# A diagonal ConvLSTM layer on one core: normalising the next block in three shares, one piece of each between cell update and h, and four stage buffers

### What does this kernel compute?

```python
def _L0_conv_ref(x, w_is, b_is, w_ss, b_ss):       # x: 16 x 128 x 64 x 64, float32
    B, C, H, W = x.shape
    xs = skew(x)                                    # row i shifted right by i: 127 diagonals
    i_s = jnp.einsum('oi,bihw->bohw', w_is, xs) + b_is[None, :, None, None]

    def step(carry, ist):
        h, c = carry
        h_shift = jnp.pad(h, ((0, 0), (0, 0), (1, 0)))[:, :, :-1]
        s_s = jnp.einsum('oi,bih->boh', w_ss[:, :, 0], h_shift) + jnp.einsum('oi,bih->boh', w_ss[:, :, 1], h) + b_ss[None, :, None]
        gates = ist + s_s
        ofi = jax.nn.sigmoid(gates[:, :3 * C])
        o, f, ig = (ofi[:, :C], ofi[:, C:2 * C], ofi[:, 2 * C:])
        g = jnp.tanh(gates[:, 3 * C:])
        c_new = f * c + ig * g
        h_new = o * jnp.tanh(c_new)
        return ((h_new, c_new), h_new)
...
x = x + _L0_conv_ref(_gn(x), ...)                   # _gn: group norm, 32 groups of 4 channels, no affine part
```

### What does the change do?

A wide block is normalised in three shares of 3, 3 and 2 images instead of two of 4; a narrow block (at most 16 rows) in two shares of 4 instead of one of 8. The first instruction of each share, one image of a wide block or the subtraction of the mean of a narrow one, stands between the step's cell update and its h; the rest stays behind the h. The stage ring has four buffers, the fourth being the space of two of chain 1's three x buffers; the order of chain 1's x buffers is turned so that its first block uses the third one. The first chunk of chain 1's statistics likewise stands between cell update and h of the first unit. A number of switches are added whose values here leave the rest as it was (no statistics on ScalarE, no store moved ahead, the same order of units).

```diff
-STAGES = 3
+STAGES = 4
 XBUF = 3
 HBUF = 2
 LEAD = 1
+STORED_EARLY = {}
+CLOSE = 1
+WAIT = 0
+SCALAR_STATS = ()
...
+def narrow(k):
+    return BLOCKS[k][3] <= NARROW
+
+
 def shares(k):
 
-    return 1 if k == 0 or BLOCKS[k][3] <= NARROW else 2
+    if k == 0:
+        return 1
+    return 2 if narrow(k) else 3
 
 
 def shares_to(k):
@@ -108,13 +124,19 @@
 
     if k + 1 == NBLK or i >= shares(k + 1):
         return None
-    each = B // shares(k + 1)
-    return i, i * each, each
+    bounds = [-(-B * part // shares(k + 1)) for part in range(shares(k + 1) + 1)]
+    return i, bounds[i], bounds[i + 1] - bounds[i]
...
+        def image_ap(m, start, size):
+
+            j = m % STAGES
+            whole = stage[:, j] if j < STAGES - 1 else x_raw[:, 1, 0:2].rearrange("p k n -> p (k n)")
+            return whole[:, start:start + size]
+
+        def x_buffer(c, k):
+
+            return (k + 2 * c) % XBUF
...
             def load_image(m):
                 if m >= STAGES:
-                    sp.wait_ge(s_stage_read, CHUNKS * (m - STAGES + 1))
+                    sp.wait_ge(s_stage_read[m % STAGES], CHUNKS * (m // STAGES))
                 for part in range(PIECES):
                     cols = slice(part * (H * W // PIECES), (part + 1) * (H * W // PIECES))
-                    sp.dma_start(stage[:, m % STAGES, cols], x[m, :, cols]).then_inc(s_stage[m % STAGES][part], 16)
+                    sp.dma_start(image_ap(m, cols.start, H * W // PIECES), x[m, :, cols]).then_inc(s_stage[m % STAGES][part], 16)
 
             def load(c, k):
                 n = OFFSET[k + 1] - OFFSET[k]
-                j = k % XBUF
+                j = x_buffer(c, k)
+                if c == 1 and j < 2 and k < XBUF:
+                    sp.wait_ge(s_stage_read[STAGES - 1], CHUNKS * (NB // STAGES))
                 if k >= XBUF:
                     sp.wait_ge(s_store[c][j], 16 * (k // XBUF))
                 sp.dma_start(x_raw[:, c, j, 0:n], x_diag[c, :, OFFSET[k]:OFFSET[k + 1]]).then_inc(s_x[c][j], 16)
...
+            def chunk_stats(n):
+
+                turn, part = divmod(n, CHUNKS)
+                m = VECTOR_STATS[turn]
+                read = s_stage_read[m % STAGES]
+                if part == 0 and turn >= 2:
+                    dve.wait_ge(s_moments, turn - 1)
+                if part % (CHUNKS // PIECES) == 0:
+                    dve.wait_ge(s_stage[m % STAGES][part // (CHUNKS // PIECES)], 16 * (m // STAGES + 1))
+                nc.vector.bn_stats(stats[:, turn % 2, part, :],
+                                   image_ap(m, part * SUB, SUB)).then_inc(read, 1)
+                if part + 1 == CHUNKS:
+                    dve.wait_ge(read, CHUNKS * (m // STAGES + 1))
+                    nc.vector.bn_aggr(moments[:, m, :],
+                                      stats[:, turn % 2].rearrange("p n k -> p (n k)")).then_inc(s_moments, 1)
...
-            def normalise(c, k, first, count):
-                src = block_ap(x_raw[:, c, k % XBUF], k)
-                dst = block_ap(x_norm[:, c], k)
+            def images_of(c, k, first, count):
+                return (block_ap(buf, k)[:, :, :, first:first + count] for buf in (x_raw[:, c, x_buffer(c, k)], x_norm[:, c]))
+
+            def each(c, k, v, first, count):
+
                 _, steps, _, rows = BLOCKS[k]
-                dve.wait_ge(s_x[c][k % XBUF], 16 * (k // XBUF + 1))
-                if rows <= NARROW:
-                    src, dst = (v[:, :, :, first:first + count] for v in (src, dst))
-                    m = slice(c * B + first, c * B + first + count)
-                    each = lambda v: v[:, m].unsqueeze(1).unsqueeze(1).to_broadcast([P, steps, rows, count])
-                    nc.vector.tensor_tensor(dst, src, each(mean), ALU.subtract).then_inc(s_centred[c], 1)
+                v = v[:, c * B + first:c * B + first + count]
+                return v.unsqueeze(1).unsqueeze(1).to_broadcast([P, steps, rows, count])
+
+            def normalise_first(c, k, part, first, count):
+
+                dve.wait_ge(s_x[c][x_buffer(c, k)], 16 * (k // XBUF + 1))
+                if narrow(k):
+                    src, dst = images_of(c, k, first, count)
+                    nc.vector.tensor_tensor(dst, src, each(c, k, mean, first, count), ALU.subtract).then_inc(
+                        s_centred[c], 1)
                     centred[c] += 1
+                else:
+                    normalise_image(c, k, first)
+
+            def normalise_rest(c, k, part, first, count):
+                if narrow(k):
+                    _, dst = images_of(c, k, first, count)
                     dve.wait_ge(s_centred[c], centred[c])
-                    nc.vector.tensor_tensor(dst, dst, each(rstd), ALU.mult).then_inc(s_norm[c], 1)
+                    nc.vector.tensor_tensor(dst, dst, each(c, k, rstd, first, count), ALU.mult).then_inc(s_norm[c], 1)
                     return
-                for b in range(first, first + count):
-                    m = c * B + b
-                    last = nc.vector.tensor_scalar(dst[:, :, :, b], src[:, :, :, b], mean[:, m:m + 1],
-                                                   rstd[:, m:m + 1], ALU.subtract, ALU.mult)
+                for b in range(first + 1, first + count):
+                    last = normalise_image(c, k, b)
                 last.then_inc(s_norm[c], 1)
+
+            def normalise_image(c, k, b):
+                src, dst = images_of(c, k, b, 1)
+                m = c * B + b
+                return nc.vector.tensor_scalar(dst, src, mean[:, m:m + 1], rstd[:, m:m + 1], ALU.subtract, ALU.mult)
...
             for u, (c, t) in enumerate(UNITS):
                 if (c, t) == (1, 0):
                     start(1)
+                chunks = range(early + late * u // LEAD, early + late * (u + 1) // LEAD) if u < LEAD else range(0)
+                k, i = place(t)
+                share = share_at(k, i)
                 cell_update(u, c, t)
+                for n in chunks[:1]:
+                    chunk_stats(n)
+                if share:
+                    normalise_first(c, k + 1, *share)
                 hidden(u, c, t)
                 add_x(c, t)
                 if u > 0:
-                    before, (k, i) = UNITS[u - 1][0], place(UNITS[u - 1][1])
-                    if share_at(k, i):
-                        split_low(before, k + 1, *share_at(k, i))
-                k, i = place(t)
-                if share_at(k, i):
-                    normalise(c, k + 1, *share_at(k, i)[1:])
-                if u < LEAD:
-                    for m in range(B + u * B // LEAD, B + (u + 1) * B // LEAD):
-                        image_stats(m)
+                    before, (kb, ib) = UNITS[u - 1][0], place(UNITS[u - 1][1])
+                    if share_at(kb, ib):
+                        split_low(before, kb + 1, *share_at(kb, ib))
+                if share:
+                    normalise_rest(c, k + 1, *share)
+                for n in chunks[1:]:
+                    chunk_stats(n)
...
```

### Where does the old version spend its time?

One profiled execution on the slowest core, in us unless ns is written; L12 is line 12 of the kernel. 1 busy time (PEld: TensorE's weight loads), 2 busy tenths in 40 slices (PEclk: granted clock), 3 DMA queues, 4 the chain that ended last, 5 costly groups with the idle time before them and its releaser, 6 DMA issues.

```text
span 1198.1 us, 22839 instructions
## 1 busy us (share of the span) xinstructions
PE 1049.5 (88%) x9380; PEld 728.3 (61%) x9380; DVE 987.9 (82%) x2375; ACT 644.5 (54%) x1266; POOL 13.4 (1%) x13
## 2 busy tenths in 40 slices
PE   1003778899999999999999999999999999999886
PEld 0003767888776665555444444555566678898886
DVE  8797888888888888878787778787877888888886
ACT  2001456666665656555554555555566666666654
POOL 3000000000000000000000000000000000000000
PEclk9555999999999999999999999999999999999998
DMA  9982121222212221211111111112111112111110
GB/s 368 408 315 99 54 77 59 67 75 85 90 54 75 87 88 61 100 66 66 66 66 67 66 64 64 60 60 91 57 65 73 56 49 76 67 58 50 53 43 29
DMA packets 28472, 107.14 MB, mean 89 GB/s; under 512 B 4048, under 2 KB 6736, under 8 KB 27344
## 3 DMA queue, kind: packets, MB, share of 16 engines
q1 hardware_dynamic: 28368, 105.69, 24.3%
HBM read 70.06 MB, written 35.62 MB: 88 GB/s over the span
## 4 chain that ended last, share of the span: by engine, by line
PE 59%; DVE 29%; issue 6%; ACT 4%; DMA 1%; SPq 0%; POOLq 0%; POOL 0%; DVEq 0%
PE gate L596 26%; PE gate L582 19%; PE gate L602 7%; PE gate L600 7%; DVE fio L383 4%; DVE x_norm L350 4%; ACT cell_g L487 4%; DVE cell_g L385 4%; DVE h_hi L398 3%; DVE h_lo L405 3%; DVE stats L283 3%; DVE h_out L403 2%; DVE x_lo L357 2%; DVE x_raw L423 2%; DMA bias_in<-in_b_ss 1%
## 5 line engine op out<-in xcount | busy, mean ns | idle before, releaser
L596 PE MATMUL gate<-h_hi,w_t 128*128 128x24 f16 (+31 forms) x4032 | 556.0, 275 | 45.3 <-DVE h_hi L398 25.6
L478 ACT ACTIVATE fio<-gate,bias,down 128x160 f32<-128x160 f32 (+29 forms) x576 | 333.9, 613 | 209.0 <-PE gate L602 207.8
L596 PEld LDWEIGHTS gate<-h_hi,w_t 128*128 128x128 f16 x4032 | 321.0, 98 | 194.7 <-DVE h_hi L398 34.7
L582 PE MATMUL gate<-x_hi,w_t 128*128 128x16 f16 (+32 forms) x2032 | 353.4, 274 | 0.0
L582 PE MATMUL gate<-x_lo,w_t 128*128 128x16 f16 (+32 forms) x1016 | 265.4, 274 | 0.0
L600 PE MATMUL gate<-h_lo,w_t 128*128 128x24 f16 (+31 forms) x1008 | 247.9, 275 | 0.0
L602 PE MATMUL gate<-h_lo,w_t 128*128 128x24 f16 (+31 forms) x1008 | 247.5, 275 | 0.0
L383 DVE TENSOR_TENSOR fio<-fio,cell_g 128x32 f32<-128x32 f32 (+32 forms) x254 | 175.7, 692 | 58.7 <-ACT cell_g L478 53.3
L582 PEld LDWEIGHTS gate<-x_hi,w_t 128*128 128x128 f16 x2032 | 177.6, 98 | 66.9
L487 ACT ACTIVATE cell_g<-cell_g 128x16 f32<-128x16 f32 (+32 forms) x254 | 106.3, 418 | 202.5 <-DVE cell_g L385 201.3
L398 DVE TENSOR_TENSOR h_hi<-fio,cell_g 128x16 f16<-128x16 f32 (+32 forms) x254 | 108.9, 429 | 118.8 <-ACT cell_g L487 118.8
(11 more groups left out here) (57 smaller groups left out, 278.8 us busy)
## 6 DMA issues: line engine op xcount, KB each, us to landing
stage<-in_x SPq DMA_DIRECT2D x64, 512.0 KB, 9.4
x_raw<-in_x_diag SPq DMA_DIRECT2D x4, 1024.0 KB, 4.8
out_diag<-x_raw SPq DMA_DIRECT2D x4, 1024.0 KB, 3.9
x_raw<-in_x_diag SPq DMA_DIRECT2D x4, 960.0 KB, 4.8
out_diag<-x_raw SPq DMA_DIRECT2D x4, 960.0 KB, 4.1
x_raw<-in_x_diag SPq DMA_DIRECT2D x4, 896.0 KB, 4.5
out_diag<-x_raw SPq DMA_DIRECT2D x4, 896.0 KB, 4.2
x_raw<-in_x_diag SPq DMA_DIRECT2D x4, 832.0 KB, 4.4
```

The source lines that it names most:

```text
L478: last = nc.scalar.activation(out, banks[c][g][:, 0:n], func, bias=bias[:, g:g + 1], scale=down[:, 0:1])
L582: last = nc.tensor.matmul(out[g][:, 0:m], w_t[:, l, g, IS, :], moving, start=not small(t) and number == 0, stop=t == 0 and number == 2, sk ...
L596: nc.tensor.matmul(out[g], w_t[:, l, g, part, :], h_hi[:, c, a + shift:a + shift + n], start=False, stop=False, skip_group_check=True)
```

### How long did it take before?

| | us |
|---|---|
| median of 3 runs | 1200.25 |
| lowest and highest | 1199.95, 1200.72 |
| the profiled execution, its own time | 1199.98 |
| its span in the profile | 1198.1 |

### What did the forecast say?

VectorE was taken to bound the statistics, growing and shrinking stages, PE 300 to 1050 us. Gains of 11 and 4 us less 2 us of cost gave net 13 us: 1187 us, range 1178 to 1196.

### What happened to the run time?

The edit saved 1.5% of the run time.

The changed kernel takes 1182.50 us (median of 4 runs, 1182.35 to 1182.54) against 1200.32 us before: a ratio of 0.9851, 95% interval 0.9834 to 0.9868, or 17.8 us less. The gain is 1.5%, clear of the noise but under 2%. The forecast was 1187 us, range 1178 to 1196.

The account below looks back on a forecast made before the run.

Parts of the forecast that it names:

- The fourth stage buffer removes no wait: Statistics: VectorE is busy 19.86 of 20 us with only three buffers, so a fourth removes no wait.
- The wide stage gives nothing: 300 to 1050 us: PE is busy 749.01 of 750 us, so what VectorE saves is worth almost nothing.
- VectorE is full in the growing and shrinking stages, and fills its wait: 110 to 300 and 1050 to 1198 us: one image, about 0.30 us, goes into the tanh wait of 0.35 us.
- the way to a slower kernel that the forecast named: Some 50 steps: piece outlasts the tanh, h_hi comes some 0.1 us later without gain: 1205 us; slower 0.06.
- The sum of the gain: 11 us in the growing stage and 4 us in the shrinking one: 110-300 us: some 45 of 63 steps fill about 0.3 us, 13 us cut to 11; 1050-1198 us: 4 us.
- The cost of the further shares: 2 us: An x_lo and cast more per block and chain, guessed 0.1 us fixed each: 2 us in blocks that matter.

### Why was the forecast right, and where it was wrong by size?

The forecast was 1187 us, 13 us faster; the measured time is 1182.5 us, 17.8 us faster. The mechanism of the gain held; the sizes of both terms, gain and cost, did not. The main cause of the gain is the first piece of each share standing in VectorE's wait for the tanh: with the shares and buffers of the change and the piece moved back behind the h, the kernel took 1208.1 us, so the placing is worth 25.6 us, and with the piece in the wait but the old number of shares it took 1183.25 us, 17.0 of the 17.8 us.

- **The fourth stage buffer removes no wait.** Right. VectorE was busy 19.86 of 20 us in the statistics before and after, and with three buffers the changed kernel took 1181.8 us.
- **The wide stage gives nothing.** Right. PE was busy 749 of 750 us there. Measured by the starts of VectorE's 254 cell updates, the changed kernel was 11.56 us ahead of the kernel before at update 112 and 11.55 us ahead at update 176, with 417 us between them.
- **VectorE is full in the growing and shrinking stages, and fills its wait.** Right. Its wait for the tanh in 110 to 300 us fell from 21.8 to 7.0 us, and in the shrinking stage from 22.4 to 12.1 us. That the place is free was tested by itself: a further, useless piece in every such wait gave VectorE 57.8 us more work, some 21 us of it in these two stages, and the kernel 0.1 us more time. The piece is longer than the forecast said: one image takes 0.37 us by itself, not a quarter of the 1.20 us that four overlapping ones take. Yet it ends with the tanh, and h_hi starts 33 ns behind the tanh's end as before. So the way to a slower kernel that the forecast named, a piece that outlasts the tanh and delays h_hi, doesn't occur here.
- **The sum of the gain: 11 us in the growing stage and 4 us in the shrinking one.** Too small. Some 0.3 us per step was right: up to cell update 80 (367 us) the changed kernel gained 17.7 us on the same shares without the piece in the wait, over 56 steps with a share, 0.32 us each. But the forecast counted 45 such steps to 300 us and cut their 13 us to 11 for want of idle PE time. By 300 us 14.0 us had been gained, the gain went on beyond, and at update 112 (556 us), with PE setting the pace, 15.4 us were left. The larger miss is the shrinking stage: from update 176 (972 us) on the placing brought 10.9 us (6.2 gained against 4.7 lost) over 44 steps with a share, 0.25 us each, and 9.5 us of it after 1050 us, where 4 us had been counted. VectorE's 22.4 us of waiting in that stage said so; the forecast discounted it because PE's idle time was smaller. PE was idle 19 us there, which had room for it. (The two gains make 26.3 us; the changed kernel's profile starts its first update 0.7 us later, hence 25.6.)
- **The cost of the further shares: 2 us.** Too small by 5.8 us. The finer shares with nothing in the wait made the kernel 7.8 us slower. Of that, 4.0 us go away with the runs of three images (with shares of 4, 2 and 2, and nothing in the wait, it took 1204.1 us), and 3.0 us are lost in the last 46 cell updates, in the narrow blocks, whose one share became two. The forecast took the fixed cost of an instruction as the only price. Its 0.1 us was a guess with no row behind it; the traces show more. An x_lo takes 1217 ns for 1024 elements and 683 for 512, a cast 1034 ns for 1024 and 826 for 768, so by estimate about 0.15 and 0.20 us are left at no elements.

That the net came out within 5 us is in part luck: the two misses have opposite signs, a gross gain of 25.6 us instead of 15 and a cost of 7.8 us instead of 2.

That shorter shares by themselves would help is a plausible reading of the 1.37 us that PE waited behind a step with four images, and it fell: finer shares with nothing in the wait lengthen the kernel. VectorE, busy 163 us and waiting 21.8 us for the tanh in the 190 us, had only some 5 us of other idle time to balance. The Trainium skill, Perfetto Trace Analysis, section Optimizing Scalar/DVE Operations, says that breaking up instructions may let work finish sooner where VectorE isn't saturated and causes gaps on other engines, and that "Grouping and performing larger operations can improve throughput if the engine is saturated". The runs agree with the second: this VectorE was saturated in those stages, and breaking up cost 7.8 us. None shows the first.

### What carries over to other kernels?

Where an in-order engine sets the pace and waits a fixed time inside every step for another engine's answer, move a piece of independent work about as long as that wait into it, and price it by the steps in which the engine is the pace; a spare piece that nothing reads shows cheaply whether the place is free. Price the splitting apart from the placing: here the placing was worth 25.6 us and the splitting cost 7.8 us. Before cutting a tile unevenly look up the mean time by shape, since the run length that the cut leaves can cost more than the elements that it saves: with shares of 4, 2 and 2 images instead of 3, 3 and 2 the same change takes 1179.6 us instead of 1182.5. And see that such a group holds one run length only.

### What did the hardware show that was not expected?

- **Runs of three.** With images innermost, eight side by side, x_lo costs (1217 - 683) / 512 = 1.04 ns per element in runs of four and (1307 - 802) / (768 - 432) = 1.50 ns in runs of three; runs of two are as fast as runs of four (686 and 683 ns for 512 elements). The cast on ScalarE of 768 elements goes from 826 to 1344 ns. The Trainium skill, Vector Engine (DVE) Microarchitecture Reference, section 5.2 (Measured stream behaviour on trn2), states 1.0417 ns per column, at which a port streams only while elements come in runs of at least two adjacent 4-byte words that start on an 8-byte boundary. By that rule the third image of a run is a word without a partner, and the trace agrees in direction, with 1.50 ns. The rule doesn't carry over to every instruction here: the normalising of one image, a tensor_scalar that hops over seven numbers after each element, took 518 ns for 256 elements and 369 ns for 96, (518 - 369) / 160 = 0.93 ns per element.
- **The granted clock of an idle PE.** In 70 to 90 us PE ran nothing in either kernel; the granted clock in the rows was 0.50 (1.2 GHz) in the profile before and 1.00 (2.4 GHz) after. Over a whole execution it was 0.954 in one run of the changed kernel and 0.995 in another, with 1182.51 and 1182.54 us. The difference in the mean clock of the two profiles, 0.957 and 0.995, is no part of the gain.
